# Two x tiles and adjacency tiles ahead of the transposed weights, and z2 sums between the weight blocks of v, in an eight-core graph attention kernel

**Profile.** One profiled execution on the slowest core, in us unless ns is written; L12 is line 12 of the kernel. 1 busy time (PEld: TensorE's weight loads), 2 busy tenths in 40 slices (PEclk: granted clock), 3 DMA queues, 4 the chain that ended last, 5 costly groups with the idle time before them and its releaser, 6 DMA issues.

```text
span 142.0 us, 2189 instructions; the slowest of 8 cores (141.4 to 142.0 us)
## 1 busy us (share of the span) xinstructions
PE 133.6 (94%) x692; PEld 124.0 (87%) x692; DVE 116.3 (82%) x254; ACT 75.0 (53%) x155; POOL 22.9 (16%) x66
## 2 busy tenths in 40 slices
PE   7979999999999999999999999999999999999920
PEld 7848989899999999999999999999999756888910
DVE  0734989999999899998999999998898296777782
ACT  3425555566666766556566565566450376813232
POOL 7950001112111111111000000000000000035540
PEclk9999999999999999999999999999999999999995
DMA  3799999995555455483825262820000000000113
GB/s 93 213 287 316 303 332 339 256 242 139 134 141 134 134 136 132 134 217 129 231 58 155 75 181 56 211 82 0 2 0 0 0 5 0 2 2 18 43 57 122
DMA packets 11407, 18.15 MB, mean 128 GB/s; under 512 B 1859, under 2 KB 5443, under 8 KB 11395
## 3 DMA queue, kind: packets, MB, share of 16 engines
q1 hardware_dynamic: 7363, 12.11, 30.4%
q0 software_dynamic: 3744, 5.54, 14.2%
q10 hardware_dynamic: 288, 0.36, 0.7%
HBM read 17.15 MB, written 0.85 MB: 127 GB/s over the span
## 4 chain that ended last, share of the span: by engine, by line
PE 81%; DMA 5%; DVE 4%; issue 3%; ACT 2%; POOL 1%; SPq 1%; POOLq 0%; DVEq 0%; ACTq 0%
PE bank L530 20%; PE bank L562 13%; PE bank L563 13%; PE bank L564 13%; DMA q<-w_sa_t_dram 5%; PE bank L608 3%; PE bank L609 3%; PE bank L610 3%; PE bank L539 2%; PE bank L546 2%; POOL moment L345 1%; PE bank L599 1%; PE bank L576 1%; PE bank L601 1%; ACT u L367 1%
## 5 line engine op out<-in xcount | busy, mean ns | idle before, releaser
L562 PE MATMUL bank<-e_hi,x_hi 128*128 128x416 f32 x104 | 36.6, 351 | 0.1
L563 PE MATMUL bank<-e_lo,x_hi 128*128 128x416 f32 x104 | 36.4, 350 | 0.0
L564 PE MATMUL bank<-e_hi,x_lo 128*128 128x416 f32 x104 | 36.4, 350 | 0.0
L379 ACT ACTIVATE e_hi<-u,c_col 128x416 fp32r<-128x416 f32 x26 | 16.8, 644 | 31.0 <-DVE u L703 28.0
L530 PE MATMUL bank<-adj,x_hi 128*128 128x416 f32 x80 | 28.0, 351 | 0.0
L530 PE MATMUL bank<-adj,x_lo 128*128 128x416 f32 x80 | 28.0, 350 | 0.0
L309 POOL DMA_DIRECT2D adj<-adj_t_dram x26 | 14.0, 559 | 50.1 <-DVE u L703 34.9
L562 PEld LDWEIGHTS bank<-e_hi,x_hi 128*128 128x128 f32 x104 | 19.5, 188 | 0.6 <-DVE e_lo L708 0.4
L564 PEld LDWEIGHTS bank<-e_hi,x_lo 128*128 128x128 f32 x104 | 19.5, 188 | 0.2
L563 PEld LDWEIGHTS bank<-e_lo,x_hi 128*128 128x128 f32 x104 | 19.5, 188 | 0.2
L674 DVE TENSOR_TENSOR x_lo<-stage,x_hi 128x512 fp32r<-128x512 f32 x22 | 15.2, 692 | 3.5 <-ACT x_hi L356 3.5
(11 more groups left out here) (131 smaller groups left out, 182.2 us busy)
## 6 DMA issues: line engine op xcount, KB each, us to landing
stage<-x_dram SPq DMA_DIRECT2D x22, 256.0 KB, 3.4
adj<-adj_t_dram POOLq DMA_DIRECT2D x26, 208.0 KB, 6.9
x_own<-x_dram SPq DMA_DIRECT2D x4, 256.0 KB, 8.4
stage<-w_gcnb_dram SPq DMA_DIRECT2D x4, 256.0 KB, 3.2
stage<-w_sa_dram SPq DMA_DIRECT2D x4, 256.0 KB, 3.1
q<-w_sa_t_dram SPq DMA_DIRECT2D x3, 256.0 KB, 5.2
w_row<-w_gate_row_dram SPq DMA_DIRECT2D x2, 256.0 KB, 15.7
out_dram<-y SPq DMA_DIRECT2D x2, 256.0 KB, 2.0
```

The lines of the kernel that those rows point to most:

```text
L379: nc.scalar.activation(e_hi[:, j % E_RING, :], u[:, j % U_RING, :], ACT.Copy, scale=c_col[:, j:j + 1]) \
L562: nc.tensor.matmul(z1[k][:, 0:OWN], hi[:, d], e_hi[:, s, :], start=(j == 0), stop=False)
L563: nc.tensor.matmul(z1[k][:, 0:OWN], hi[:, d], e_lo[:, s, :], start=False, stop=False)
L564: ins = nc.tensor.matmul(z1[k][:, 0:OWN], lo[:, d], e_hi[:, s, :], start=False, stop=(j == LAST))
```

**Starting point.**

| what | us |
|---|---|
| time, median of 3 runs | 143.86 (143.63 to 145.92) |
| time of the profiled execution | 143.84 |
| its span, slowest core | 142.0 (all cores 141.4 to 142.0) |
| TensorE matmul busy | 133.6 (94%) |
| VectorE busy | 116.3 (82%) |
| ScalarE busy | 75.0 (53%) |
| TensorE busy from 0 to 7 us, 7 to 14 us | 5.94, 6.09 |
| TensorE busy from 21 to 40 us, 40 to 100 us | 18.93, 60.00 |

**Task.**

```python
def gnn(x, adj, W_sa, a_sa, W_gcnb, b_gcnb, Wa, ba, Wb, bb):   # x 3327x512, adj 3327x3327, all float32
    type_sum = adj @ x
    attn_a = sigmoid(concatenate([type_sum, x], axis=1) @ Wa.T + ba)
    attn_b = sigmoid(concatenate([type_sum, x], axis=1) @ Wb.T + bb)
    h = x @ W_sa
    scores = (h @ a_sa[0, :512])[:, None] + (h @ a_sa[0, 512:])[None, :]
    e = where(adj != 0, exp(-leaky_relu(scores, 0.01)), 0.0)
    x_a = (e / (sum(e, axis=1, keepdims=True) + 1e-05)) @ h
    x_b = adj @ (x @ W_gcnb) + b_gcnb
    return sigmoid(attn_a * x_a + attn_b * x_b)

out = layernorm(x + gnn(...), axis=-1)
```

**Patch.**

- The first adjacency tile is loaded first on ScalarE's queue, into a slot of `u`, and VectorE copies it into `adj`. The small `a_col` goes behind it on the same queue. The second adjacency tile is issued earlier by GpSimd.
- SyncE's queue starts with x tile 0, then weight blocks 0 and 1, x tile 1, weight blocks 2 and 3, and then the other tiles.
- ScalarE and VectorE split x tiles 0 and 1 between the weight blocks.
- TensorE sums z2 of tile 0 before blocks 0 and 1 of v and z2 of tile 1 before blocks 2 and 3. z2 of tiles 2 to 6 comes before z1 of tile 0; z1 of tile 0 is followed by z1 of tile 1 directly, and from there on z1 of j by z2 of j + 6, as before.
- The first part of z2 of tile 2 stands ahead of the spreading of v. The first three of the four `left` dots follow one another, without a split between them. Two of the twelve warm matmuls at the start are gone, and so are the three before the last weight block.
- In tile 0's weights, the low part of x tile 6 comes between `e_lo` and `esum`, and `right(1)` behind both.

```diff
--- before.py
+++ after.py
@@ -38,7 +38,7 @@
 E_RING = 4
 LEAD = 6
 SPLIT_AHEAD = 7
-WARM = 12
+WARM = 10
 FILL = 3
 ROWS = 5
 
@@ -167,6 +167,7 @@
         staged = [sem(f"staged{s}") for s in range(STAGES)]
         w_t_loaded = [sem(f"w_t_loaded{k}") for k in range(KT)]
         adj_loaded = [sem(f"adj_loaded{s}") for s in range(ADJ_RING)]
+        first_adj_loaded, first_adj_ready = sem("first_adj_loaded"), sem("first_adj_ready")
         a_loaded, vectors_loaded, stored = sem("a_loaded"), sem("vectors_loaded"), sem("stored")
 
         warm_ready, ident_zero, ident_ready, ones_ready, consts_ready = (
@@ -227,6 +228,13 @@
                 eng.wait_ge(own_loaded[n], 16)
             else:
                 eng.wait_ge(staged[(n - CHUNKS) % STAGES], 16 * ((n - CHUNKS) // STAGES + 1))
+
+        def wait_adj(eng, j):
+            s = j % ADJ_RING
+            if j == 0:
+                eng.wait_ge(first_adj_ready, 1)
+            else:
+                eng.wait_ge(adj_loaded[s], 16 * (j // ADJ_RING + (s > 0)))
 
         def weight(w):
 
@@ -271,10 +279,13 @@
                 done = own_loaded[n] if n < CHUNKS else staged[(n - CHUNKS) % STAGES]
                 sp.dma_start(raw(n), source).then_inc(done, 16)
 
-            sp.dma_start(a_col[:, :, :], a_sa).then_inc(a_loaded, 16)
-            for k in range(1, KT):
+            load(0)
+            for k in range(2):
                 sp.dma_start(w_t[:, k, :], w_sa_t[k]).then_inc(w_t_loaded[k], 16)
-            for n in range(CHUNKS + STAGES):
+            load(1)
+            for k in range(2, KT):
+                sp.dma_start(w_t[:, k, :], w_sa_t[k]).then_inc(w_t_loaded[k], 16)
+            for n in range(2, CHUNKS + STAGES):
                 load(n)
 
             for g in range(2):
@@ -314,6 +325,7 @@
             nc.gpsimd.affine_select(out=ident[:, :], in_=ident[:, :], compare_op=ALU.not_equal, fill=1.0, base=0,
                                     pattern=[[-1, P]], channel_multiplier=1).then_inc(ident_ready, 1)
             pool.wait_ge(ident_ready, 1)
+            load_adj(1)
             nc.gpsimd.tensor_tensor(fold[0:ROWS + 1, 0:2], ident[0:ROWS + 1, 0:2], ident[0:ROWS + 1, 2:4], ALU.add) \
                 .then_inc(fold_ready, 1)
             nc.gpsimd.tensor_tensor(fold[0:ROWS + 1, 2:4], ident[0:ROWS + 1, 4:6], ident[0:ROWS + 1, 6:8], ALU.add) \
@@ -323,7 +335,7 @@
             nc.gpsimd.memset(esum[:, :], 0.0).then_inc(consts_ready, 1)
             for n, value in enumerate((-0.5, 1.5, -1.0)):
                 nc.gpsimd.memset(factor[:, n:n + 1], value).then_inc(consts_ready, 1)
-            for j in range(TILES):
+            for j in range(2, TILES):
                 load_adj(j)
 
             pool.wait_ge(consts_ready, 4)
@@ -402,17 +414,23 @@
                     .then_inc(chunk_ready, 1)
 
 
-            nc.scalar.dma_start(w_t[:, 0, :], w_sa_t[0]).then_inc(w_t_loaded[0], 16)
-            for o in range(KT):
+            def weight_hi(o):
                 act.wait_ge(w_t_loaded[o], 16)
                 nc.scalar.copy(w_t_hi[:, o, :], w_t[:, o, :]).then_inc(w_t_hi_ready, 1)
+
+            nc.scalar.dma_start(u[:, 2, :], adj_t[0]).then_inc(first_adj_loaded, 16)
+            nc.scalar.dma_start(a_col[:, :, :], a_sa).then_inc(a_loaded, 16)
+            split_hi(0)
+            weight_hi(0)
+            weight_hi(1)
+            split_hi(1)
+            weight_hi(2)
+            weight_hi(3)
             act.wait_ge(v_summed, 1)
             nc.scalar.mul(v_hi, v_bank[:, :], -STEEP).then_inc(v_hi_ready, 1)
-            split_hi(0)
-            split_hi(1)
+            split_hi(2)
             act.wait_ge(v_r_spread, 1)
             nc.scalar.copy(v_r[:, :], v_r_bank[:, :]).then_inc(v_r_ready, 1)
-            split_hi(2)
             split_hi(3)
             split_hi(4)
             act.wait_ge(l_spread, 1)
@@ -488,20 +506,18 @@
                 for _ in range(n):
                     nc.tensor.matmul(warm_bank[:, 0:P], warm[:, 0:P], warm[:, 0:P], start=True, stop=True)
 
-            def sum_v():
-
+            def add_v(o):
+
+                block_o = slice(o * P, (o + 1) * P)
                 pe.wait_ge(a_spread, 2)
-                for o in range(KT):
-                    block_o = slice(o * P, (o + 1) * P)
-                    if o == KT - 1:
-                        fill(FILL)
-                    pe.wait_ge(w_t_hi_ready, o + 1)
-                    nc.tensor.matmul(v_bank[:, :], a_hi[:, block_o], w_t_hi[:, o, :], start=(o == 0), stop=False)
-                    nc.tensor.matmul(v_bank[:, :], a_lo[:, block_o], w_t_hi[:, o, :], start=False, stop=False)
-                    pe.wait_ge(w_t_lo_ready, o + 1)
-                    ins = nc.tensor.matmul(v_bank[:, :], a_hi[:, block_o], w_t_lo[:, o, :], start=False,
-                                           stop=(o == KT - 1))
-                ins.then_inc(v_summed, 1)
+                pe.wait_ge(w_t_hi_ready, o + 1)
+                nc.tensor.matmul(v_bank[:, :], a_hi[:, block_o], w_t_hi[:, o, :], start=(o == 0), stop=False)
+                nc.tensor.matmul(v_bank[:, :], a_lo[:, block_o], w_t_hi[:, o, :], start=False, stop=False)
+                pe.wait_ge(w_t_lo_ready, o + 1)
+                ins = nc.tensor.matmul(v_bank[:, :], a_hi[:, block_o], w_t_lo[:, o, :], start=False,
+                                       stop=(o == KT - 1))
+                if o == KT - 1:
+                    ins.then_inc(v_summed, 1)
 
             def spread_v_hi(h, into):
 
@@ -521,7 +537,7 @@
 
             def sum_z2(j):
 
-                pe.wait_ge(adj_loaded[j % ADJ_RING], 16 * (j // ADJ_RING + 1))
+                wait_adj(pe, j)
                 pe.wait_ge(lo_ready, tile_split(j))
                 hi, lo = tile(j)
                 for k in range(KT):
@@ -533,7 +549,7 @@
 
             def first_z2(j):
 
-                pe.wait_ge(adj_loaded[j], 16)
+                wait_adj(pe, j)
                 pe.wait_ge(hi_ready, tile_split(j))
                 for k in range(KT):
                     nc.tensor.matmul(z2[k][:, 0:OWN], tile(j)[0][:, k * P:(k + 1) * P], adj[:, j, :], start=(j == 0),
@@ -614,24 +630,31 @@
 
             pe.wait_ge(warm_ready, 1)
             fill(WARM)
-            sum_v()
+            first_z2(0)
+            second_z2(0)
+            add_v(0)
+            add_v(1)
+            first_z2(1)
+            second_z2(1)
+            add_v(2)
+            add_v(3)
             fill(FILL)
+            first_z2(2)
             spread_v_hi(1, v_l_bank)
             spread_v_hi(0, v_r_bank)
-            first_z2(0)
             spread_v_lo(1, v_l_bank, v_l_spread)
             spread_v_lo(0, v_r_bank, v_r_spread)
-            second_z2(0)
-            for j in range(1, 3):
+            second_z2(2)
+            first_z2(3)
+            second_z2(3)
+            first_z2(4)
+            spread_l()
+            second_z2(4)
+            for j in range(5, LEAD + 1):
                 first_z2(j)
                 second_z2(j)
-            first_z2(3)
-            spread_l()
-            second_z2(3)
-            for j in range(4, LEAD):
-                first_z2(j)
-                second_z2(j)
-            for j in range(TILES):
+            sum_z1(0)
+            for j in range(1, TILES):
                 sum_z1(j)
                 if j + LEAD < TILES:
                     sum_z2(j + LEAD)
@@ -699,7 +722,7 @@
                     return
                 w = u[:, j % U_RING, :]
                 dve.wait_ge(exp_done, j + 1)
-                dve.wait_ge(adj_loaded[j % ADJ_RING], 16 * (j // ADJ_RING + 1))
+                wait_adj(dve, j)
                 nc.vector.scalar_tensor_tensor(w, adj[:, j % ADJ_RING, :].bitcast(F32), 0.0, w, ALU.not_equal,
                                                ALU.min).then_inc(masked, 1)
 
@@ -714,15 +737,9 @@
                 w, c = u[:, j % U_RING, :], c_col[:, j:j + 1]
                 dve.wait_ge(masked, j + 1)
                 dve.wait_ge(c_ready, j + 1)
-                if j == 0:
-
-                    remainder(j, w, c)
-                    dve.wait_ge(consts_ready, 1)
-                else:
-                    dve.wait_ge(esum_steps, j)
+                dve.wait_ge(esum_steps, j)
                 nc.vector.scalar_tensor_tensor(esum[:, :], w, c, esum[:, :], ALU.mult, ALU.add).then_inc(esum_steps, 1)
-                if j > 0:
-                    remainder(j, w, c)
+                remainder(j, w, c)
 
             def take_z2(k):
                 dve.wait_ge(z2_hi_ready, k + 1)
@@ -743,37 +760,50 @@
             nc.vector.tensor_copy(a_hi_halves, a_halves).then_inc(a_spread, 1)
             dve.wait_ge(a_spread, 1)
             nc.vector.tensor_tensor(a_lo_halves, a_halves, a_hi_halves.bitcast(F32), ALU.subtract).then_inc(a_spread, 1)
+
+            def weight_lo(o):
+                dve.wait_ge(w_t_hi_ready, o + 1)
+                nc.vector.tensor_tensor(w_t_lo[:, o, :], w_t[:, o, :], w_t_hi[:, o, :].bitcast(F32), ALU.subtract) \
```

(35 more changed lines are left out.)

**Estimate beforehand.** The start of TensorE's steady stretch, bound by v and its last weight block, sets the time: 3.5 us later v plus 0.5 of chain is 4.0, a little back in smaller waits, giving 147.6 us, range 145.4 to 149.3.

**After the run.** Slower: a run takes 6.2% more time than it did.

The changed kernel takes 152.9 us (152.4 to 156.2) against 144.2 us: the ratio is 1.0615, 95% interval 1.0575 to 1.0654. It is slower, as forecast, but by 8.7 us where 3.7 us were forecast (147.6 against 143.9), and outside the stated range. The 156.2 us is an execution in which the cores of one die showed a lower clock; such executions are left out of the ratio.

What follows compares the result with a forecast made beforehand.

Steps and rivals of the forecast that it cites:

- the first mechanism: At the start: v's end follows the last weight block's landing, so v ends about 3.5 us later, near 14.8.
- the gaps of v: On TensorE before z1 of tile 1: two z2 tiles moved ahead only add slack, winning only if v ends no later.
- One reading under it: On TensorE: z1 of tile 0 started right behind its own e_lo, at 22.7 us.
- Three places are 4.0 us: On SyncE's queue: the last weight block goes from third to sixth, at 1.35 us a place.
- 0.4 for an earlier start: On SyncE's queue: it starts about 0.4 us earlier, against the three places' 4.0 us.
- The way to the other side: GpSimd's adjacency loads yield, the weight block lands only about 1 us later, the chain loses 1.5 us: 143.3 us, no slower.
- the chain, +0.5 forecast: From v's end to e_lo of tile 1: terms of +0.4, -0.6 and +0.7 us sum to +0.5.
- the first z2 part of tile 2 ahead of v's spreading, +0.4: In the chain behind v: this part waits for its split and stands ahead of the spreading, +0.4 us.
- mask(1) waiting for exp of tile 1, +0.7: In the chain: right(1) behind the split of tile 6 leaves mask(1) waiting for ScalarE's exp, +0.7 us.
- fewer splits between the dots and before e_lo of tile 0, -0.6: In the chain behind v: fewer splits at these places shorten it by 0.6 us.

**Why the prediction was wrong.**

The forecast was slower by 3.7 us, 147.6 us with a range to 149.3; measured were 152.9 us against 144.2. The direction held, and so did the first mechanism, that a later last weight block makes v end later; one cost was not seen, and one was taken with the wrong sign.

**Main cause.** The end of the small product v starts a chain through VectorE and ScalarE, up to the low part of e of tile 1 (e_lo), behind which TensorE works almost without a gap. The change made v end 6.7 us later (11.3 to 18.0 us on the slowest cores) and the chain 1.9 us longer (14.9 to 16.8). Of the 6.7 us, 4.2 are the later landing of the last weight block, which two x tiles and one more weight block now precede on its queue; the other 2.5 us come from a TensorE that idled for 4.6 us and ran at its lower clock afterwards. The new load order alone, put into the kernel before, took 148.0 us against 143.8.

**Right: the gaps of v are not worth filling.** The prediction said that TensorE does the same work before its steady stretch either way, z2 of seven tiles and z1 of one, so that z2 moved ahead only adds slack where the chain binds. The traces bear it out: from e_lo of tile 1 to the end both kernels take 115.8 to 116.0 us on every core. With the faults of the start repaired (a_col first, 16 warm matmuls, the mask first) the kernel with early z2 sums still took 148.9 us, no less than the 148.0 of the load order without them. One reading under it was loose: z1 of tile 0 did not wait for its e_lo, as its first matmul, at 22.89 us, follows the last z2 sum without a gap. Only z1 of tile 1 waited (0.42 us), which changes nothing in the sum.

**Nearly right: the queue.** "Three places are 4.0 us", less 0.4 for an earlier start, was put at 3.5 us. The last block was split 3.4 us later as the mean of eight cores, close to the forecast, but 4.2 us later on the slowest. The order of the queue accounts for 3.3 of these: put into the kernel before by itself, it had the latest core's block split at 12.62 us, against 9.37 before and 13.58 in the changed kernel. The rest is a wider spread between the cores. All seven runs with the changed kernel's loads have it (latest core 13.1 to 14.0), while their means stay at 12.2 to 12.6; which of the moved loads spreads them was not isolated. The way to the other side that the forecast named, a block that lands only 1 us later because GpSimd's adjacency loads give way, did not come about on any core (2.1 us later at the least). That the order alone cost 4.2 us in time has another part in it: v then ended 2.5 to 2.9 us behind the split on five cores instead of 1.9. On one of them TensorE had idled 2.3 us for a block, and on all five a matmul of the last block took 0.63 us instead of 0.40. The Trainium skill, "DMA: Bandwidth & Descriptors", section "Issuing engines are not separate DMA queues", says that transfers issued by different engines share the same 16 DMA engines and interleave; the trace agrees, as the three queues together moved 299 GB/s between 7 and 14 us before and 293 after, whatever the order on each.

**Missed: the start of TensorE, 2.5 us.** The prediction took v's end to follow the last block by 1.9 us as before, and never asked when the adjacency tile and a_col would be there. a_col, 4 KB, went from the head of SyncE's queue to a place behind 208 KB on ScalarE's, and landed 7.0 us after its issue instead of 2.9. VectorE takes its work in order, and a's casts stand ahead of the copy of the adjacency tile, so z2 of tile 0, now the first real work of TensorE, began at 9.7 us, though the high part of x tile 0 was made by 5.7. The wait alone cost little, the lower clock most: after idling from 5.1 us TensorE was granted 0.50 from 8 us on and until past 14, that is its level of 1.2 GHz instead of 2.4, and z2 of tile 0 with two blocks of v took 5.2 us. With 28 warm matmuls to bridge the gap, and z2 beginning no earlier on that core (9.85 us), the same work took 3.0 us, v ended 2.1 us behind its last block, and the kernel took 150.7 us. In that run v ends 6.1 us behind the start of z2 of tile 0 on seven of eight cores; from 9.73 us on that gives 15.8 for v's end, an estimate, so that of the 2.5 us some 2.2 are the lower clock and 0.3 the late start. The Trainium skill, "TensorE: Matmul & The Clock Gate", section "What's actually happening", has these two levels and says that an idle TensorE is at the lower one. The trace agrees, with 1.00 up to 7 us and 0.50 from 8 us. Issuing a_col first recovered 1.5 us (151.15 us; ratio 1.051 instead of 1.0615) and no more, since the adjacency tile itself landed 3.9 to 6.6 us after its issue.

**Mis-sized: the chain, +0.5 forecast and +1.9 measured.** Two of its three terms were right: the first z2 part of tile 2 ahead of v's spreading, +0.4 (measured 0.46 at the first dot), and mask(1) waiting for exp of tile 1, +0.7 (measured 0.6). The term that failed is the third, fewer splits between the dots and before e_lo of tile 0, -0.6. The closer dots did take 0.4 off before exp of tile 0; but from exp to e_lo of tile 0 it took 1.2 us more (2.10 before, 3.29 after). The forecast counted the splits and did not look at their order: the low part of x tile 5 now stands in front of mask(0), and ScalarE makes its high part only after exp of tile 0. VectorE idled 2.0 us for it, the last 0.6 of them with the mask ready to run, and then did the split first. With the mask put back in front the chain fell from 16.8 to 15.6 us on all cores, 1.2 us, and the kernel took 151.1 us, in part because v ended 0.7 us earlier in that run.

**The account.** With a_col first, 16 warm matmuls and the mask first, the loss against the kernel before fell from 8.7 us to 5.0 (148.9 less 143.9), by 3.7 us: the 2.5 at the start of TensorE and the 1.2 of the mask. What is left on the slowest core is 4.2 us of the weight block's landing and 0.7 us of the chain, 4.9 us. Not tried: seven tiles ahead of z1 without the change in load order, and an adjacency tile that lands in time.

**What to carry to other kernels.**

Find the instruction from which the rest of the kernel always takes the same time, here e_lo of tile 1, and price a change by what it does to the chain up to there; work that is moved ahead of that chain on an engine with slack was worth nothing here, and what it pushed back in its queue was paid in full. When a program gives an engine new first work, follow every input of that work to its landing, small ones behind large ones above all, and read the order on each in-order engine up to it. When TensorE waits at the start, price the wait and then the matmuls after it at their slower time.

**What the runs showed of the hardware that was not expected.**

- A transfer of 4 KB (a_col) landed 2.9 us after its issue at the head of an empty queue, and 7.0 us after it right behind one of 208 KB, on the slowest core. With only those two exchanged in the changed kernel it landed within 3.0 to 3.5 us on all cores, and the 208 KB tile, now issued second, at 1.2 us, took 3.9 to 6.6 us while the other two queues were filling.
- TensorE idled from 5.1 us; its granted clock was 1.00 up to 7 us, 0.85 as the mean of the next microsecond and 0.50 after that. It was still 0.50 from 13 to 14 us, when TensorE had been busy since 9.7.
- The granted clock of a row can hide the lower level. On one core with a_col issued first it reads 1.00 in every microsecond from 5 to 17 us, while the same matmul took 0.63 us at 11.2 and 0.39 us at 15.2. Two cores of the changed kernel (3 and 5) read 1.00 as well while matmuls of v took 0.63 us. The duration and spacing of matmuls of one shape tell the level more surely.

```profile
10.00:11.00 1.00, 1.00 (x4) 1.00 1.08 316
11.00:12.00 1.00, 1.00 (x3) 1.00 1.10 345
```

These are the windows of that core (length, TensorE busy, granted clock, DMA share, GB/s): three or four instructions in a microsecond at a clock said to be full, where it does six from 15 to 16 us, also at 1.00.
